# Where the experts' phases of the first pair stand in the last batch of the bias-table attention

## What was changed

In the last batch of stage a the phases stood behind steps 6, 7, 8, 11, 12, 13, in the order 0 to 5. Now phases 0, 1, 3 and 4 (TensorE's part) stand behind steps 6, 7, 9 and 11. Phase 2 (first products and gelus) stands behind step 15, where ScalarE has issued all exponentials, and uses the score banks 0 and 1. VectorE's masking of the hidden values (its phase 4) stands behind step 15 as well. TensorE's phase 5 stands between the last values of the attention and the transposes of its output, in banks 0 and 1. TensorE's phase 3 no longer waits for the gelus in this pair, and its wait for the sums of phase 5 moves from before the last values into the start of stage b. VectorE's phase 5 stands at `side(16)` instead of behind step 13.

```diff
@@ -586,8 +586,9 @@
             side(s)
         side(NH)
 
-    def pe_finish():
+    def pe_finish(side):
         values(last, NG - 1)
+        side()
         transpose_out(last)
 
     return dict(
@@ -672,7 +673,7 @@
             pool.wait_ge(xt_ps, m - 1)
         normalise_by_pool(c, xh[:, m % 2], m % c["batches"]).then_inc(xh_done, 1)
 
-    def pe_phase(m, p, bank):
+    def pe_phase(m, p, bank, hidden_apart=False):
         u = m % 2
         if p == 0:
             pe.wait_ge(xh_done, m + 1)
@@ -695,7 +696,8 @@
             ins.then_inc(h_ps, 1)
         elif p == 3:
             pe.wait_ge(picked_done, m // 2 + 1)
-            pe.wait_ge(h_sb, m + 1)
+            if not hidden_apart:
+                pe.wait_ge(h_sb, m + 1)
             for t in range(TPB):
                 ins = pe.transpose(bank[0:NE, t * P:(t + 1) * P], picked[:, u * TPB + t, :], c["ident"][:, :])
             ins.then_inc(pick_ps, 1)
@@ -765,7 +767,7 @@
                 up["take_moments"](m, part)
 
     return dict(up=up, load=load, pad=pad, fold=fold, prepare=prepare, norm=norm, pe_phase=pe_phase, act_phase=act_phase,
-                dve_phase=dve_phase, ready=ready, h_sb=h_sb, PHASES=PHASES)
+                dve_phase=dve_phase, ready=ready, h_sb=h_sb, masked_done=masked_done, PHASES=PHASES)
 
 
 
@@ -1079,11 +1081,12 @@
             ins = pe.matmul(ps_y[:, t * P:(t + 1) * P], att_t[:, t * P:(t + 1) * P], wo[:, :], start=True, stop=True)
         ins.then_inc(y_ps, 1)
 
-    def pe_start():
+    def pe_start(before_state):
         pe.wait_ge(weights, n_weights)
         transpose_x(0)
         project_qk(0)
         project_v(0)
+        before_state()
         pe_state(0)
         transpose_x(1)
         project_qk(1)
@@ -2416,7 +2419,12 @@
                 phase(m, p, bank(m - 2) if k == 3 and p < 3 else f_bank[m])
 
 
-        in_a = dict(zip((6, 7, 8, 11, 12, 13), range(6))).get
+        in_a = {6: 0, 7: 1, 9: 3, 11: 4, 15: 2, 16: 5}.get
+
+        def f_in_a(phase, p):
+            for m in range(2):
+                phase(m, p, bank(m) if p in (2, 5) else f_bank[m])
+
         in_r_first = {1: 3, 3: 4, 5: 5}.get
 
 
@@ -2547,9 +2555,10 @@
         @block.scalar
         def _(_act):
             f_pair = lambda k, p: f_phase(f["act_phase"], k, p)
+            f_first = lambda _, p: f_in_a(f["act_phase"], p)
             a["act_start"]()
             for n in range(B):
-                a["act_batch"](n, whole_pair(f_pair, 0, in_a) if n == last else nothing)
+                a["act_batch"](n, whole_pair(f_first, 0, in_a) if n == last else nothing)
             a["act_finish"]()
             b["act_start"]()
 
@@ -2587,9 +2596,15 @@
                 if s == 12:
                     f["prepare"](bank(6))
 
+            def in_a_last(s):
+                if s == 15:
+                    f_in_a(f["dve_phase"], 4)
+                elif in_a(s) is not None and s != 11:
+                    f_in_a(f["dve_phase"], in_a(s))
+
             a["dve_start"]()
             for n in range(B):
-                a["dve_batch"](n, in_a_first if n == 0 else whole_pair(f_pair, 0, in_a) if n == last else nothing)
+                a["dve_batch"](n, in_a_first if n == 0 else in_a_last if n == last else nothing)
             a["dve_finish"]()
             dve.wait_ge(f["up"]["measured"], 2)
             b["dve_start"]()
@@ -2669,18 +2684,30 @@
             def in_a_last(s):
                 if in_a(s) == 0:
                     pe.wait_ge(a["f_done"], last)
-                if in_a(s) is not None:
-                    f_pair(0, in_a(s))
+                elif in_a(s) == 2:
+                    pe.wait_ge(a["m_done"], NH * B)
+                if s < NH and in_a(s) is not None:
+                    f_in_a(f_first, in_a(s))
+
+            def f_first(m, p, bank):
+                f["pe_phase"](m, p, bank, hidden_apart=True)
+
+            def f_results():
+                f_in_a(f_first, 5)
+                pe.wait_ge(f["masked_done"], 2)
 
             for n in range(B):
                 a["pe_batch"](n, (in_a_first, in_a_second, nothing, in_a_last)[n])
-            pe.wait_ge(f["up"]["summed"], 2)
-            a["pe_finish"]()
+            a["pe_finish"](f_results)
             pe.wait_ge(a["f_done"], B)
             pe.wait_ge(a["o_done"], NG * B)
             pe.wait_ge(a["co_done"], B * NH // 2)
             pe.wait_ge(a["ce_done"], B * NH // 2)
-            b["pe_start"]()
+
+            def f_added():
+                pe.wait_ge(f["up"]["summed"], 2)
+
+            b["pe_start"](f_added)
 
             def in_b_first(s):
                 if s == 0:
```

## What the kernel has to compute

```python
x = x + _L0_attn_a_ref(_layernorm(x), ...)      # stage a: softmax(q k / sqrt(8) + table[i - j]) v, 16 heads
x = x + _L0_ffn_ref(_layernorm(x), ...)         # stage f: the experts, below
x = x + _L0_attn_b_ref(_layernorm(x), ...)      # stage b: linear attention
...                                             # stage f again, then the second layer

def _L0_ffn_ref(x, Wg, ln_scale, ln_bias, W1, b1, W2, b2):
    ...
    top1 = jnp.argmax(xt @ Wg.T, axis=-1)
    ...
        h = jax.nn.gelu((xhat * s_e + b_e) @ w1 + bb1, approximate=False)
        out = h @ w2 + bb2
        mask = (top1 == eid)[:, None].astype(out.dtype)
        return (y + mask * out, None)
```

## The kernel as it stood

| | |
|---|---|
| median of 3 runs | 576.41 us (576.13 to 579.13) |
| profiled execution, core 4 (the slowest): span | 572.8 us |
| spans of the 8 cores | 566.3 to 572.8 us, mean granted clock 0.960 to 0.975 |
| busy share: PE, DVE, ACT, POOL | 86%, 63%, 56%, 41% |
| chain of waits: PE, DVE, ACT, issue | 66%, 14%, 8%, 6% |
| 76 to 92 us (inside stage a): busy ACT, DVE, PE | 15.58, 15.03, 14.79 of 16.00 us, granted clock 1.00 |
| 92 to 109 us (most of the last batch): busy ACT, PE, DVE | 15.37, 13.89, 11.33 of 17.00 us, granted clock 0.90 |
| 113.6 to 120 us (end of stage a): busy PE, DVE, ACT, POOL | 3.71, 2.78, 1.07, 4.51 of 6.40 us, granted clock 0.84 |

### Its profile

How to read it: one execution, slowest core, us unless ns; L and a number is a source line. 1 busy time by engine, 2 the same in 40 slices (tenths; PEclk the granted TensorE clock), 3 DMA queues, 4 the chain that set the end, 5 groups by cost and what they waited for, 6 DMA issues and landing times.

```text
span 572.8 us, 12152 instructions; the slowest of 8 cores (566.3 to 572.8 us)
## 1 busy us (share of the span) xinstructions
PE 495.3 (86%) x4068; PEld 368.8 (64%) x4068; DVE 363.4 (63%) x1269; ACT 318.7 (56%) x909; POOL 236.5 (41%) x479
## 2 busy tenths in 40 slices
PE   2788999768888789999999999799778999998885
PEld 1466667545655567878878786367456868776562
DVE  7778899537666635645646467646756656656676
ACT  1577999734122356564655553436387666776433
POOL 5552342068431434534083001623056563645244
PEclk9988999878899859999999999999999999999899
DMA  6662100030000011411020000000000000000000
GB/s 161 180 182 63 48 11 1 2 87 16 1 1 3 7 50 42 173 29 29 1 58 1 1 1 2 2 0 2 0 2 2 1 1 1 2 2 2 1 10 28
DMA packets 22669, 17.26 MB, mean 30 GB/s; under 512 B 3648, under 2 KB 21200, under 8 KB 22224
## 3 DMA queue, kind: packets, MB, share of 16 engines
q1 hardware_dynamic: 21384, 15.90, 10.0%
q10 hardware_dynamic: 1224, 0.59, 0.4%
HBM read 9.67 MB, written 0.52 MB: 18 GB/s over the span
## 4 chain that ended last, share of the span: by engine, by line
PE 66%; DVE 14%; ACT 8%; issue 6%; POOL 2%; SPq 2%; DMA 2%; DVEq 0%; ACTq 0%; POOLq 0%
PE banks L1547 8%; PE banks L1567 4%; PE banks L2313 4%; PE banks L2283 4%; PE banks L2266 4%; PE banks L1557 3%; PE banks L529 3%; PE banks L1786 3%; PE banks L2292 3%; PE banks L2325 3%; PE banks L1584 3%; PE banks L2269 2%; PE banks L542 2%; PE banks L693 2%; DVE x_stream L1910 2%
## 5 line engine op out<-in xcount | busy, mean ns | idle before, releaser
L2046 POOL TENSOR_SCALAR r_pt<-r_pt,c_share 128x128 f32<-128x128 f32 (+1 forms) x128 | 53.3, 429 | 81.2 <-DVE c_share L2169 81.2
L1329 ACT ACTIVATE r_prob<-banks,r_nmax 128x256 f32<-128x256 f32 x128 | 51.3, 485 | 52.0 <-DVE r_nmax L1436 52.0
L1436 DVE TENSOR_REDUCE r_nmax<-banks 128x2 f32<-128x512 f32 x64 | 41.2, 685 | 47.3 <-PE banks L1557 44.1
L1547 PE MATMUL banks<-r_kt,r_spread 128*128 128x256 f32 x256 | 61.7, 385 | 0.0
L326 ACT ACTIVATE a_prob<-a_sc,a_nmax 128x256 f32<-128x256 f32 x128 | 55.5, 502 | 8.9 <-DVE a_nmax L415 8.9
L2080 ACT ACTIVATE r_pt<-r_pt,c_nmax 128x128 f32<-128x128 f32 (+1 forms) x128 | 56.6, 449 | 0.0
L415 DVE CUSTOM_DVE_ANT_0 a_sc<-banks,a_bias 128x256 f32<-128x256 f32 x128 | 47.9, 418 | 11.2 <-PE banks L519 8.1
L1547 PEld LDWEIGHTS banks<-r_kt,r_spread 128*128 128x128 f32 x256 | 47.2, 194 | 5.6
L120 POOL TENSOR_SCALAR root<-moments 128x2 f32<-128x2 f32 x32 | 6.2, 193 | 104.4 <-DVE moments L153 94.8
L529 PE MATMUL banks<-ident,a_prob 128*128 128x128 f32 x256 | 42.9, 295 | 5.8 <-ACT a_prob L326 2.4
L2160 DVE CUSTOM_DVE_ANT_0 r_pt<-banks,c_mask 128x128 f32<-128x128 f32 (+1 forms) x128 | 37.0, 353 | 9.4 <-PE banks L2283 9.0
(11 more groups left out here) (266 smaller groups left out, 1165.7 us busy)
## 6 DMA issues: line engine op xcount, KB each, us to landing
a_bias<-in_a_bias SPq DMA_DIRECT2D x3, 1024.0 KB, 8.9
r_stack<-r_parts SPq DMA_DIRECT2D x45, 64.0 KB
a_stack<-a_parts SPq DMA_DIRECT2D x42, 64.0 KB
a_bias<-in_a_bias SPq DMA_DIRECT2D x2, 512.0 KB, 6.6
x_stream<-in_x SPq DMA_DIRECT2D x4, 128.0 KB, 2.9
g_w<-in_g_w SPq DMA_DIRECT2D x1, 512.0 KB, 3.9
c_wq<-in_c_wq SPq DMA_DIRECT2D x1, 512.0 KB, 4.2
c_wk<-in_c_wk SPq DMA_DIRECT2D x1, 512.0 KB, 5.1
```

The costliest lines, as they stand in the source:

```text
L1329: ins = act.activation(prob[:, s % 4, i, :], ps_s[:, s % 4, i * SEQ:(i + 1) * SEQ], ACT.Exp, bias=nmax[:, s % 4, i:i + 1], scale=-1.0)
L1436: dve.tensor_reduce(nmax[:, s % 4, :], ps_s[:, s % 4].rearrange("p (i k) -> p i k", i=2), AX.X, ALU.min).then_inc(m_done, 1)
L1547: pe.matmul(ps_s[:, s % 4, i * SEQ:(i + 1) * SEQ], spread[:, u, q0:q0 + UQ].rearrange("p q h t -> p (q h t)"), kt[:, u, :], start=i == 0, ...
L2046: ins = pool.tensor_scalar(prob[:, at, span], prob[:, at, span], 0.0, share[:, at, t:t + 1], ALU.add, ALU.mult)
```

## On the chip

Change in run time: +1.0%.

The changed kernel takes 582.77 us (median of 7 runs) against 576.41 us (median of 7) for the kernel before: a ratio of 1.0102, with a 95% interval of 1.0075 to 1.0130, so about 5.9 us slower. In some executions the cores of one die run at a lower clock and end several per cent later: the medians of times count these, the ratios leave them out, and where the profiled execution is such a one the cores of the other die are read.

The account below looks back on a forecast made before the run. ScalarE was taken to set the pace in the last batch's steps: 5.3 us won, 3.4 given back, 1.9 net, plus 0.2 for a table load, against a partly recovered clock cost of 1 to 2, giving 574.9 us (572.6 to 577.3).

Parts of the forecast that it names:

- The last exponential ends at about 106 instead of 111.3: Last batch's steps in stage a: 4.2 us for the removed pause and about one more for TensorE's intrusions.
- The tail grows by 3.4 us: Last exponential to stage b's first transpose: 8.7 us before; after, 6.1 us to about 112, stage b at about 118.
- The chain of sum, moments, root and normalised x: Behind the first batch's results: sum and moments on VectorE 1.25 us, root and normalisation on GpSimd 3.35.
- The low clock could cost 1 to 2 us on results and transposes: TensorE idles about 2.6 us before the last values; low clock follows, partly repaid by a faster stage b start.
- it had TensorE done before GpSimd: Before stage b: TensorE's results 2.75 us, transposes 1.6 and division 0.9 end no later than about 118.
- The gelu table load at 135.35 vanishes: On ScalarE at 135.35: one table load goes, but TensorE is busy under it, so 0.2 us.
- The strongest way to the other side: Serial tail at low clock, GpSimd late, stage b over a microsecond later: 577.6 us; slower by over 0.5% 0.10.

## Looking back

### Why the prediction was wrong

The prediction was 574.9 us, in a range of 572.6 to 577.3; measured was 582.77, with a ratio of 1.0102. The main cause: moving gelus and results behind the last exponential made the line from there to stage b's first transpose 5 us longer even at full clock (8.55 us before; 13.6 with TensorE's pauses filled, the sum of the medians 6.8 and 6.8), while the steps of the last batch won only 2 to 3 us; and the two new pauses of TensorE on that line, 2.7 us for the gelus and 1.9 to 2.7 us for GpSimd's normalised x, brought low-clock stretches there and in stage b. With both pauses filled by 40 idle transposes, and nothing else changed, the loss fell from 1.0102 to 1.0043, that is from 5.9 to 2.5 us. So about 3.4 us are the pauses and the clock behind them, and about 2.5 (1.3 to 3.7 by the interval) the longer line net of what the steps won. The granted clock bears this out: over the executions that enter the ratios it averages 0.967 to 0.968 before, 0.961 in the changed kernel and 0.970 with both pauses filled. The forecast of 574.9 us itself is 576.4 less the 1.9 and 0.2 us won, plus some 0.6 for the clock that the prediction doesn't state.

Point by point:

- *The last exponential ends at about 106 instead of 111.3, 5.3 us won.* This step failed. From the first transpose of the experts' pair to the last exponential the median over the cores went from 15.85 to 13.7 us: 2.15 won. The 4.2 us of table loads and gelus in the steps were real, but the others worked under them: TensorE ended the first products and did a step's values, and VectorE took maxima. Without them ScalarE waited 0.97 us for maxima, behind the choice on VectorE, and 1.3 to 2.9 us for the transposed choice, whose copies the change also moved from step 11 to step 9; the prediction had no term for that move. Cores that kept the full clock in these steps show the sizes: 14.6 us before, 12.2 changed, and 11.2 with the two phases that transpose and spread the choice put back behind steps 11 and 12. So 3.4 of the 5.3 us could be had at a like clock, and the move of the choice cost 1.0 of these.
- *The tail grows by 3.4 us: 6.1 us from the last exponential to the end of the last values, then 6.0 to stage b.* The mechanism was right, the terms too small. On a core that kept the full clock the two parts took 6.7 and 6.4 us (from 108.1 over 114.8 to 121.2 us), and on the profiled core, with results at the low clock, 6.7 and 7.3. The largest miss in the first part is the last transposes, eight matmuls and 1.1 us where four and 0.6 were counted. So the tail grew by 4.4 us at full clock and by 5.3 on the profiled core. The table load's 1.28 us was right: with an identity in place of the gelu the last values came 1.1 us sooner. The Trainium skill, in "ScalarE: Activation LUTs", section "What ACT_TABLE_LOAD costs", gives about 1283 ns for the load itself; the trace agrees with 1.28 us. The drain of about 1380 ns that the Trainium skill adds there to each switch does not show here: in the kernel before the gelus end at 101.51 us, and the next exponential starts at 102.83 us, the load between them included. The chain of sum, moments, root and normalised x was put at 4.6 us and took 4.6.
- *The low clock could cost 1 to 2 us on results and transposes, and part of it comes back at stage b's start.* This is the other step that failed. From the last values to stage b's first transpose the low clock cost 0.9 us (7.7 instead of 6.8). Five of the six cores with a low clock there did run stage b's start at 1.00, but it gave nothing back: they took 7.0 to 7.2 us to the first scores, against a median of 6.5 before, as GpSimd's features came late. The two cores without it ran that start at 0.62 and 0.78, in 8.2 and 7.7 us. And the 33 us behind that ran at a lower clock than before (median 0.84 instead of 0.89), for which the prediction had no term. It looked at one pause, the one before the last values. It didn't count the second, for GpSimd, which followed from its own sum: it had TensorE done before GpSimd.
- *The gelu table load at 135.35 vanishes, for 0.2 us.* It vanished (ScalarE has 907 instructions instead of 909), and no gain from it can be seen.
- *The strongest way to the other side: the low clock on the serial tail, and GpSimd's x late, 577.6 us.* This was what happened, at a larger size. Its price was put at 1.2 us over the kernel before, and slower by over 0.5% got a chance of 0.10. It came to 5.9 us: stage b started 3.8 us later by the medians, where somewhat over one was foreseen, and then lost 2.15 us more to its first sum, for which there was no term.
- GpSimd's order behind stage b's first transpose was missed: with the sums 5 us later, two roots, two normalisations and the root of batch 3 stand in one row ahead of stage b's first features, and TensorE waits up to 1.0 us for these. With the features ahead of that root, stage b's first scores came 6.1 us after its first transpose instead of 7.0 to 7.2 us, on cores at full clock.

What stays open is the price of the line by itself, and the share of each pause. The price of the line is what is left when the clock is as before, and with both pauses filled the medians agree with it: the steps to the last exponential took 3.1 us less than before, from there to the last values 1.15 more, to stage b's first transpose 3.9 more and to its first scores 0.6 more, together 2.55 us, and 0.65 more to stage b's first sum. But leaving the results out, which shortened the line by 2.1 us at full clock, did not make the kernel faster by that: with the first pause filled and the second in part it took 582.25 us, at a lower clock behind it. Filling the second pause alone was not tried.

### What to carry to other kernels

A pause on one engine in the middle of a stage is worth taking out only for what the others didn't do under it, and what is taken out must not be put where each link waits for the one before it. Here 4.2 us taken out of the steps won 2 to 3 us, and put between the last work of one stage and the first of the next they and the results cost 5. When a change makes new pauses for TensorE, look at the granted clock for tens of microseconds behind them; filling a pause with idle matmuls is a cheap test of what it costs, but fill all the pauses of the stretch: here one left over, of 2.7 us, brought the low clock all the same.

### What was not expected of the hardware

- Filling the pause for the gelus alone, 2.35 us of transposes, gave nothing that stands clear of the noise (582.34 us, ratio 1.0085 against 1.0102); filling the next one too gave 3.4 us against the changed kernel (578.46 us, ratio 1.0043). In the first case the granted clock fell behind the pause that was left, to 0.50 from stage b's first transpose to its first scores on three cores.
- The low clock came after pauses of only 2.7 us with work between them, and, with the results left out, on three cores after one of 1.6 us. It is a matter of two levels: on one core of the changed kernel, in a stretch granted 0.62, the same two matmuls took 0.70 us at 122.09 and 1.22 at 127.36, and on three cores of the run with the first pause filled the whole stretch to the first scores was granted 0.50. The Trainium skill, in "TensorE: Matmul & The Clock Gate", "Part 1: The HAM clock gate", has TensorE at either 1.2 or 2.4 GHz, and the trace agrees: a granted clock such as 0.62 is the mean of a stretch with both.
- Leaving work out need not save time: without the pair's results, with the first pause filled and the second in part, the kernel took 582.25 us (ratio 1.0062 to 1.0127), against 578.46 (1.0022 to 1.0065) with the results in it and both pauses filled.
